# Layer norm statistics spread over the partitions by a ones matmul in place of a chain of SBUF transfers

### What is the reference?

```python
def _layernorm(x, axis=-1, eps=1e-5):
    m = jnp.mean(x, axis=axis, keepdims=True)
    v = jnp.var(x, axis=axis, keepdims=True)
    return (x - m) / jnp.sqrt(v + eps)
...
x = _layernorm(x + _L0_attn_ref(x, ...), axis=-1)
x = _layernorm(x + _L0_ffn_ref(x, ...), axis=-1)
```

### What was edited?

Each of the two statistics (mean, reciprocal deviation) was copied to partition 0 of a 128-partition buffer and doubled seven times, from k to 2k partitions, 16 transfers in all. Now a matmul with a 1 x 128 row of ones as the stationary operand and the 1 x 512 statistics row as the moving one writes the row to all 128 partitions of a PSUM bank. It uses the two banks that held the sums; VectorE reads its second operand from them, and they are released after the last of the two passes.

```diff
+    onesr = sb("onesr", [1, 128], F32)
...
             st_V = cV.n
-            sy.wait_ge(cV.sem, st_V)
-            cS.inc(sy.dma_start(out=mu_bc[0:1, 0:W], in_=stat[0:1, 0 * TC:0 * TC + W]), 16)
-            cS.inc(sy.dma_start(out=rs_bc[0:1, 0:W], in_=stat[0:1, 4 * TC:4 * TC + W]), 16)
-            for k in [1, 2, 4, 8, 16, 32, 64]:
-                sy.wait_ge(cS.sem, cS.n)
-                cS.inc(sy.dma_start(out=mu_bc[k:2 * k, 0:W], in_=mu_bc[0:k, 0:W]), 16)
-                cS.inc(sy.dma_start(out=rs_bc[k:2 * k, 0:W], in_=rs_bc[0:k, 0:W]), 16)
-            bc_S = cS.n
-            ve.wait_ge(cS.sem, bc_S)
-            mu3 = mu_bc[:, 0:W].rearrange("p (o t) -> p o t", o=1).broadcast_to([128, DT, W])
-            rs3 = rs_bc[:, 0:W].rearrange("p (o t) -> p o t", o=1).broadcast_to([128, DT, W])
+            te.wait_ge(cV.sem, st_V)
+            cT.inc(te.matmul(pb[b1][:, 0:W], onesr[:], stat[0:1, 0 * TC:0 * TC + W],
+                             start=True, stop=True), 1)
+            cT.inc(te.matmul(pb[b2][:, 0:W], onesr[:], stat[0:1, 4 * TC:4 * TC + W],
+                             start=True, stop=True), 1)
+            bc_T = cT.n
+            ve.wait_ge(cT.sem, bc_T)
+            mu3 = pb[b1][:, 0:W].rearrange("p (o t) -> p o t", o=1).broadcast_to([128, DT, W])
+            rs3 = pb[b2][:, 0:W].rearrange("p (o t) -> p o t", o=1).broadcast_to([128, DT, W])
             o3 = out_b.rearrange("p (d t) -> p d t", t=W)
             cV.inc(ve.tensor_tensor(o3, i3, mu3, ALU.subtract))
             cV.inc(ve.tensor_tensor(o3, o3, rs3, ALU.mult))
+            release_bank(b1, cV)
+            release_bank(b2, cV)
...
+        cV.inc(ve.memset(onesr[:], 1.0))
```

### What did one profiled run look like?

One profiled execution on the slowest core, in us unless ns is written; L12 is line 12 of the kernel. 1 busy time (PEld: TensorE's weight loads), 2 busy tenths in 40 slices (PEclk: granted clock), 3 DMA queues, 4 the chain that ended last, 5 costly groups with the idle time before them and its releaser, 6 DMA issues.

```text
span 8355.3 us, 44004 instructions; the slowest of 8 cores (8267.4 to 8355.3 us)
## 1 busy us (share of the span) xinstructions
PE 3797.6 (45%) x16480; PEld 2025.6 (24%) x16480; DVE 4786.5 (57%) x1407; ACT 1400.6 (17%) x1270; POOL 247.3 (3%) x252
## 2 busy tenths in 40 slices
PE   3887332232233210535335344353442284857575
PEld 2666222122222210212112111121110031323232
DVE  1211086687769777979889789898722222222222
ACT  0111032232233232212112112121100000000000
POOL 0000000000000000000000000000000000000000
PEclk9988666666666655767667677676676697978788
DMA  6433876666766631020120220202101275757564
GB/s 97 117 101 117 117 120 100 106 85 106 116 95 101 111 76 40 0 55 20 36 55 0 55 38 18 55 7 49 45 33 45 66 128 104 127 108 121 108 121 88
DMA packets 472270, 645.01 MB, mean 77 GB/s; under 512 B 35902, under 2 KB 363966, under 8 KB 452078
## 3 DMA queue, kind: packets, MB, share of 16 engines
q0 software_dynamic: 380816, 352.01, 27.5%
q1 hardware_dynamic: 91246, 290.19, 14.0%
HBM read 796.49 MB, written 134.87 MB: 111 GB/s over the span
## 4 chain that ended last, share of the span: by engine, by line
DVE 48%; DMA 23%; PE 14%; ACT 7%; another core or an unknown queue 5%; issue 3%; DVEq 0%; SPq 0%; ACTq 0%; POOLq 0%; POOL 0%
DVE h_b L121 27%; DVE dBu L121 9%; DMA wr<-WrT 9%; DVE y_acc L121 8%; ACT dAb L121 4%; PE PP L963 4%; PE PP L410 2%; DMA sres_b<-sres_sp 2%; PE PP L465 2%; PE PP L784 1%; PE PP L425 1%; DMA mu_bc<-mu_bc 1%; DMA rs_bc<-rs_bc 1%; DMA gbc_b<-gbc_b 1%
## 5 line engine op out<-in xcount | busy, mean ns | idle before, releaser
L121 DVE TENSOR_TENSOR_SCAN h_b<-dAb,dBu 128x4112 f32<-128x4112 f32 x256 | 2233.6, 8725 | 246.5 <-ACT dBu L121 227.0
L699 PE MATMUL PP<-y_acc,sid 128*128 128x512 f32 x2048 | 1199.9, 752 | 1786.0 <-DVE y_acc L121 1786.0
L561 PE MATMUL PP<-y_acc,Cb_b 128*128 128x256 bf16 x4096 | 683.2, 339 | 1504.8 <-DMA Cb_b<-W_dt 891.4
L121 DVE TENSOR_TENSOR dBu<-du_b,Bb_b 128x4096 f32<-128x4096 f32 x256 | 1132.9, 4425 | 27.7 <-DVE du_b L121 0.5
L699 PEld LDWEIGHTS PP<-y_acc,sid 128*128 128x128 f32 x2048 | 488.7, 246 | 2496.7 <-issue 2496.7
L121 ACT ACTIVATE dAb<-d_b,A_bc 128x4096 f32<-128x4096 f32 x256 | 950.5, 3713 | 747.0 <-DMA sres_b<-sres_sp 375.9
L963 PE MATMUL PP<-ue,wr 128*128 128x512 bf16 x4096 | 926.4, 389 | 215.0 <-DVE ue L121 112.1
L561 PEld LDWEIGHTS PP<-y_acc,Cb_b 128*128 128x128 bf16 x4096 | 489.4, 121 | 1674.9 <-issue 1533.5
L963 PEld LDWEIGHTS PP<-ue,wr 128*128 128x128 bf16 x4096 | 405.2, 100 | 737.8 <-issue 286.4
L121 DVE TENSOR_TENSOR y_acc<-h_b,Cb_b 128x4096 f32<-128x4096 f32 x128 | 566.5, 4426 | 13.7 <-DVE h_b L121 0.5
L121 ACT ACTIVATE carry<-h_b 128x16 f32<-128x16 f32 x256 | 58.7, 229 | 2928.3 <-DVE h_b L121 2928.3
(11 more groups left out here) (93 smaller groups left out, 1894.0 us busy)
## 6 DMA issues: line engine op xcount, KB each, us to landing
Cb_b<-W_dt POOLq DMA_DIRECT2D x128, 1024.0 KB, 12.1
wr<-WrT POOLq DMA_DIRECT2D x64, 2048.0 KB, 14.8
u_sp<-u_b SPq DMA_DIRECT2D x20, 2048.0 KB, 7.2
u_b<-u_sp SPq DMA_DIRECT2D x20, 2048.0 KB, 17.6
d_sp<-sres_b POOLq DMA_DIRECT2D x16, 2048.0 KB, 12.2
d_b<-d_sp SPq DMA_DIRECT2D x16, 2048.0 KB, 9.6
Bb_b<-bc_hbm SPq DMA_DIRECT2D x16, 2048.0 KB, 36.7
xib_sp<-xib_b SPq DMA_DIRECT2D x16, 1024.0 KB, 8.7
```

Of the source, the lines that this page charges most:

```text
L121: inst = fn(*a, **k)
L561: cT.inc(te.matmul(pb[bb][:, 0:TA], slab[:, kt * 256 + i * 128: kt * 256 + (i + 1) * 128], xib2[:, kt * TA:(kt + 1) * TA], start=(kt == 0) ...
L699: cT.inc(te.matmul(PP[:, zb * 512:(zb + 1) * 512], sid128[:], y_acc[:, zb * 512:(zb + 1) * 512], start=(n == 0), stop=(n == NST - 1)), 1 i ...
```

### What were the times without the change?

| what | before |
| --- | --- |
| time, median of 3 runs | 8344.34 us (8336.11 to 8349.66) |
| profiled execution: time / span of its slowest core | 8356.83 us / 8355.3 us |
| spans of the eight cores | 8267.4 to 8355.3 us |
| VectorE busy | 4786.5 us (57%) |
| TensorE busy, matmuls | 3797.6 us (45%) |
| ScalarE busy | 1400.6 us (17%) |
| chain that ended last, share of the span | `DMA mu_bc<-mu_bc` 1%, `DMA rs_bc<-rs_bc` 1%, `DMA wr<-WrT` 9% |
| expert weight loads, time to landing | `wr<-WrT`, 64 loads, median 14.8 us |

### What was predicted before the run?

Every engine waits on serial transfers in each norm: 253 us, less 31 for matmuls and 1 for PSUM reads, saves 221; 8344 - 221 = 8123 us, plus 5 us allowed for loads gives 8128 us, range 8105 to 8155.

### Faster or slower?

Change in run time: -2.6%.

The changed kernel took 8117.17 us (median of 8 runs, 8100.86 to 8142.2); the kernel before, in the same comparison, took 8340.83 us (8330.06 to 8353.55). The ratio is 0.9735, 95% interval 0.972 to 0.9749: 223.7 us faster. The slowest core was core 6 before and is core 7 after; its span fell from 8355.3 to 8117.9 us, and the profiled execution took 8119.45 us.

The account below looks back on a forecast made before the run.

Parts of the forecast that it names:

- The whole wait was on the path that sets the end: Eight layer norms: VectorE's 253.3 us idle on the spreading transfers, 31.7 us each, is overlapped by nothing.
- The price of the matmul pair: Per norm: four slow passes, 3.4 us, plus 0.5 us of hand-overs, 3.9 us; 31 us in all.
- the clock of other work: Outside the spreading: two extra matmuls per norm change the clock of nothing that matters; no time added.
- The PSUM operand: Two big VectorE passes per norm: reading one operand from PSUM costs at most 0.1 us per pass, about 1 us in all.
- The 5 us given back by the expert weight loads: Last stage: shorter norms leave fewer pauses of the memory between cores' loads of about 15 us; 5 us allowed.
- the forecast's strongest way to a slower kernel: Last stage: contention makes 72 loads take 19 us instead of 15, 288 us back, 8411 us; no separate chance given.
- the first two loads of the next chunk: Between chunks: these loads, 30 us, still fit inside the shortened gap of about 100 us and stay hidden.
- the starting point: Whole kernel before the change: taken as 8344 us, from which the saving was subtracted.

### Why was the prediction right?

The forecast was 8128 us for the kernel whose layer norms spread their statistics by two matmuls in place of sixteen transfers; it took 8117.17 us, against 8340.83 us before. The main cause of the 223.7 us gained is the one named ahead: in eight layer norms, every engine stood still for 31.7 us (253.3 us of VectorE's idle time) while sixteen transfers of 2 KB to 128 KB ran one after another. Now the same wait is 4.08 us, 32.6 us in all. The difference, 220.7 us, is the measured gain within its interval (0.972 to 0.9749, or 209 to 234 us). An agreement closer than that interval is partly luck.

**The whole wait was on the path that sets the end.** The forecast took the wait of all eight norms, 253 us, as time that nothing else fills. Right. While the transfers of the kernel before ran, no engine computed. The transfer engines moved 17 GB/s, and the spreading's own 512 KB in 31.6 us make that rate, so no other load was hidden behind it either (core 6, fifth norm: the window, busy us and count of TensorE, its weight load, VectorE, ScalarE and GpSimd, then granted clock, share of the transfer engines, GB/s):

```profile
7037.40:7069.00 31.60, 0.00 (x0) 0.00 (x0) 0.00 (x0) 0.00 (x0) 0.00 (x0) 0.50 0.08 17
```

The activation loads of the next chunk come behind the norm on the same queue. Averaged over eight cores, the time from the first norm's reciprocal to the last one's, which holds seven spreadings, became 28.1 us shorter for each, at 27.6 us less wait; from the last reciprocal to the end, which holds the eighth, it became 27.4 us shorter. With the change made only in the four norms after the output projection, the first of these times fell by 27.9 us per changed norm and the second not at all. Made only in the four norms after the experts, they fell by 29.6 us per changed norm and by 27.5 us. Over the seven spreadings the two halves sum to 200.6 us, against 196.6 us for both at once.

**Why the chain of transfers cost so much.** It is a count of round trips far more than of bytes. The sixteen steps took 1.98 us each on average, 1.70 us for one row of 2 KB and 2.35 us for 64 rows. When the two transfers of each step were put in flight together, with the same bytes, the chain took 20.9 us instead of 31.7 us, eight steps of 2.6 us, and the kernel took 8285.07 us beside 8380.32 us for the kernel before on the same chip. The Trainium skill, "DMA: Bandwidth & Descriptors", section "Anatomy of one DMA", puts the fixed part of a transfer at about 2.0 us, fitted on transfers of GpSimd; these SyncE transfers inside SBUF agree, with 1.98 us per step.

**The price of the matmul pair.** The forecast was 3.9 us per norm: two float32 matmuls as four passes at the slow clock, 3.4 us, and 0.5 us of hand-overs. Right within 0.2 us: 4.08 us. Four passes at 0.85 us are 3.4 us, and the hand-overs took 0.7 us instead of the estimated 0.5 us. That the passes themselves are the price was shown by issuing the pair four times: the wait went to 14.3 us, twelve passes at 0.85 us more, and the kernel took 8225.62 us, beside 8380.32 us for the kernel before on that chip. The forecast used the slow passes, and it was right to: the granted clock was 0.50 of full speed, that is 1.2 GHz, over the pair. That the pair would leave the clock of other work alone also held: the matmuls of the experts took 389 ns each before and 388 ns after.

**The PSUM operand.** The forecast allowed up to 0.1 us more for each of the two large VectorE passes of a norm, 1 us in all. It cost nothing: 4421 to 4422 ns with one operand read from PSUM and repeated eight times over, 4425 to 4426 ns with it in SBUF. The 13 ns that separated a 512-wide add with a PSUM operand from one without were too small to matter, and did not reappear.

**The 5 us given back by the expert weight loads.** The forecast allowed 5 us for cores that disturb each other's loads more when their norms are shorter. Of this nothing showed, though 5 us are less than the interval of the total can resolve. The median time to landing of the 64 routed loads, averaged over the eight cores, was 15.0 us before and 15.0 us after (14.6 to 15.4 and 14.9 to 15.2 by core), so the forecast's strongest way to a slower kernel, 72 loads at 19 us each and 8411 us, was nowhere near. The forecast also had the first two loads of the next chunk (30 us) stay hidden in a gap of about 100 us, and they did: between the last expert matmul of one chunk and the first of the next there are still 110 us (6855.4 to 6965.3 us in the kernel after), and what ended TensorE's wait there was VectorE's first product (`DVE ue`), not a load:

```profile
6965.32 16.92 PE L965 MATMUL PP<-ue,wr 128*128 128x512 bf16 x69 [24.07 <-DVE ue L121]
```

**What is left.** The forecast lies 11 us above the measured time. 4 us of that are the starting point: it took 8344 us for the kernel before, and the larger comparison gave 8340.83 us. 5 us are the allowance for the loads. The remaining 3 us, by which the gain exceeds the shortened waits, are inside the interval and are not explained. The scatter ahead of the norms is larger: in the two profiled executions the mean core reached its first reciprocal after 6066.4 us before and 6049.6 us after, 16.8 us apart, and no spreading has run by then.

### What carries over to other kernels?

When a chain of small transfers is serial and every engine is idle for its length, count the transfers and multiply by the round trip that the trace shows for one; its removal is then worth the whole wait, once the timeline shows that no other work or load is hidden behind it. A row on one partition reaches all 128 by one float32 matmul with a row of ones, here at two passes of 0.85 us for 512 columns, and VectorE read the result from PSUM as fast as from SBUF (4421 against 4425 ns). Price such a matmul at the slow clock, also when several follow each other: here sixteen passes in a row stayed slow.

The same pattern is still in the changed kernel. In the last stage the gates are spread by chains of doubling transfers too (`gbc_b`), and VectorE waited 98.3 us in all for them, in four waits:

```profile
L121 DVE SCALAR_TENSOR_TENSOR ue<-u_b,ones,gbc_b 128x4096 bf16<-128x4096 f32 x32 | 143.5, 4484 | 380.2 <-PE PP L965 260.8 <-DMA gbc_b<-gbc_b 98.3 <-DMA u2b_b<-u2b_b 20.6
```

What a matmul in their place would give was not tried.

### What did the runs show of the hardware that was not expected?

When the pair of spreading matmuls was issued four times in a row, its sixteen float32 passes of 512 columns, back to back for 14 us, with a stationary operand of one row and 128 columns, ran at a granted clock of 0.50 from first to last, 0.85 us apart. In the same norm, in the sums that ended 13 us earlier, passes of the same 512 columns with a stationary operand of 128 rows and one column had started at 0.50, after 23.2 us of idle time, and were at 1.00 before the sixteenth. At the pace of those sums, sixteen passes in 9.4 us, the wait in the kernel that issued the pair four times in a row would have been about 4 us shorter per norm, an estimated 34 us in all.

The Trainium skill, "TensorE: Matmul & The Clock Gate", Part 1, says that the throttled clock is the default and that sustained matmul activity releases it. The sums agree with that, from 0.50 to 1.00. The sixteen passes of the spreading do not, with 0.50 over 14 us, and the measurement decides. Why they stayed there was not tried and stays open: the two kinds of passes differ in the rows and in the columns of the stationary operand, and in the idle time ahead of them (12.8 against 23.2 us).
